# A two-layer graph network block on eight cores: another order on all engines, head weights turned on the chip, weights split in pieces, low parts waited for late, and no matmuls on zeros

## The diff under test

Calls of each engine come in another order, and most PSUM banks are renumbered. Besides:

- The transposed adjacency and the transposed head weights are no longer loaded. TensorE transposes both on the chip (4 and 16 transposes), and ScalarE copies the turned head weights out of PSUM. The attention columns are computed from them directly.
- The first weights arrive and are split in two halves, as are the head weights and the output weights; VectorE does one half of the head weights' low part.
- A product waits for the high part of its late operand only, runs two passes, then waits for the low part.
- The features carry +1, so that the ELU of a head needs no clip of its own: max(x+1, min(exp(x), 1)) - 1, with the -1 in the split that follows.
- Low parts, normalisations and biases are dealt out anew. GpSimd has 3 low parts of the hidden layer in place of 13.
- No matmul on zeros is issued.

```diff
-            sp.dma_start(wij[:, :, :, :], l0_wt).then_inc(wij_in, 16)
+            for f in range(DT):
+                sp.dma_start(wij[:, f], l0_wt[:, f]).then_inc(wij_in[f], 16)
             sp.dma_start(adj_i, adj.rearrange("(t p) m -> p t m", p=P)).then_inc(adj_in, 16)
-            sp.dma_start(adj_ti[:, :].rearrange("p (t n) -> p t n", t=NT), adj_t.rearrange("(t p) m -> p t m", p=P)).then_inc(adj_t_in, 16)
-            sp.dma_start(wv_t[:, :, :], w_heads_t.rearrange("h (t p) f -> p (h t) f", p=P)).then_inc(heads_t_in, 16)
...
-            def wv_low():
-                low(wv_s[1][:, :, :], wv, wv_s[0][:, :, :], wv_hi, 1, wv_lo)
+            def wv_low(f):
+                low(wv_s[1][:, f, :], wv[:, f, :], wv_s[0][:, f, :], wv_hi, f + 1, wv_lo)
...
-            def product(dst, terms):
-                passes = [(l[i], r[j]) for l, r in terms for i, j in ((0, 0), (0, 1), (1, 0))]
-                for n, (lhs, rhs) in enumerate(passes):
-                    last = nc.tensor.matmul(dst, lhs, rhs, start=(n == 0), stop=(n == len(passes) - 1))
+            def products(outs, late, ready, n):
+                first, second = [(0, 0), (0, 1) if late == "lhs" else (1, 0)], [(1, 0) if late == "lhs" else (0, 1)]
+                for step, orders in enumerate((first, second)):
+                    if step == 1:
+                        pe.wait_ge(ready, n)
+                    for k, (dst, fresh, terms) in enumerate(outs):
+                        passes = [(l[q], r[w]) for q, w in orders for l, r in terms]
+                        for m, (lhs, rhs) in enumerate(passes):
+                            closing = k == len(outs) - 1 or outs[k + 1][1]
+                            last = nc.tensor.matmul(dst, lhs, rhs, start=(fresh and step == 0 and m == 0),
+                                                    stop=(closing and step == 1 and m == len(passes) - 1))
...
+            def turn_adjacency():
+                pe.wait_ge(degrees, NT)
+                turn_over(tiles(BANK_AD), adj_f).then_inc(ad_psum, 1)
+            def turn_w(h):
+                pe.wait_ge(heads_in[h], 16)
+                for f in range(DT):
                     for o in range(DT):
+                        c = NF + h * D + o * P
+                        last = nc.tensor.transpose(tiles(BANK_WT[h])[:, o, f * P:(f + 1) * P], wv[:, f, c:c + P], ident[:, :])
+                last.then_inc(wt_psum, 1)
+            def head_columns(h):
+                pe.wait_ge(wt_kept, h + 1)
+                for f in range(DT):
+                    for o in range(DT):
+                        last = nc.tensor.matmul(head_column[:, h * DT + f, :], wv_t[:, h * DT + o, f * P:(f + 1) * P], a_h[:, h, o, :],
+                                                start=(o == 0), stop=(o == DT - 1))
...
-            warm_up(12, 0)
             turn_h1(0)
-            warm_up(7, 1)
+            turn_adjacency()
             first_products(0)
...
-            warm_up(3, 7)
...
-            warm_up(4, 2)
...
-            warm_up(2, 2)
             ffn_output(3)
-            warm_up(3, 2)
             ffn_output(4)
...
+            def keep_wt(h):
+                act.wait_ge(wt_psum, h + 1)
+                nc.scalar.activation(wv_t[:, h * DT:(h + 1) * DT, :], tiles(BANK_WT[h]), ACT.Copy).then_inc(wt_kept, 1)
...
-                nc.scalar.activation(wh_s[0][:, :, c * CW:(c + 1) * CW], pair(BANK_WH[c][b])[:, :, 0:CW], ACT.Copy).then_inc(wh_hi[c], 1)
+                nc.scalar.activation(wh_s[0][:, :, c * CW:(c + 1) * CW], pair(BANK_WH[c][b])[:, :, 0:CW], ACT.Copy, bias=1.0).then_inc(wh_hi[c], 1)
...
-                    last = nc.scalar.activation(p[h], tiles(BANK_PV[h][u]), ACT.Exp)
+                    last = nc.scalar.activation(p[h], tiles(BANK_PV[h][u]), ACT.Exp, bias=minus_one[:, :])
...
+                nc.vector.scalar_tensor_tensor(out=hh[h], in0=p[h], scalar=1.0, in1=tiles(BANK_PV[h][b]),
+                                               op0=ALU.min, op1=ALU.max).then_inc(hh_ready[h], 1)
```

More of the change, by code:

```diff
@@ L338, in _ @@
             rstd_1(3)
-            x_plus_bias(2)
             rstd_2(0)
-            wv_low()
+            wv_low(1)
+            rstd_2(1)
             x1_plus_beta(0)
+            wo_low(0)
             x_plus_bias(3)
+            normalise(0, 0)
+            normalise(2, 0)
+            x1_plus_beta(1)
+            rstd_2(2)
+            normalise(3, 0)
+            wo_low(1)
+            pt_low(2, 0)
+            normalise(0, 1)
+            ht_low(2, 0)
+            normalise(2, 1)
+            rstd_2(3)
             w1_low()
+            normalise(1, 1)
+            x1_plus_beta(2)
+            pt_low(1, 1)
             w2_low()
[L346 to L363, removed]
-            x1_plus_beta(3)
[L365 to L387, removed]
+            normalise(0, 2)
+            out_plus_b2(0)
+            pt_low(3, 2)
+            normalise(1, 3)
+            normalise(3, 3)
+            pt_low(1, 3)
+            normalise(2, 3)
+            pt_low(3, 3)
+            rstd_3(0)
+            out_plus_b2(1)
+            pt_low(2, 3)
+            hidden_low(1)
+            ht_low(1, 3)
+            ht_low(0, 3)
+            x1_plus_beta(3)
+            rstd_3(1)
             out_plus_b2(2)
-            rstd_3(1)
-            hidden_low(2)
             out_plus_b2(3)
@@ L420, in warm_up @@
                     nc.tensor.matmul(bank[:, k, :], zeros[:, 0:P], zeros[:, :], start=True, stop=True)
-            def head_rows():
-                pe.wait_ge(heads_t_in, 2 * 16)
-                for h in range(H):
-                    for o in range(DT):
[L427 to L436, removed]
+            def turn_adjacency():
+                pe.wait_ge(constants, CONST_IDENT)
+                pe.wait_ge(degrees, NT)
+                turn_over(tiles(BANK_AD), adj_f).then_inc(ad_psum, 1)
@@ L438, in turn_h1 @@
             def turn_h1(b):
                 pe.wait_ge(constants, CONST_IDENT)
-                pe.wait_ge(h_full, b + 1)
+                pe.wait_ge(h_full, NT * (b + 1))
                 turn_over(tiles(BANK_H1T[b]), h_f).then_inc(h1t_psum, 1)
             def first_products(b):
[L445 to L450, removed]
@@ L451, in first_products @@
-                last.then_inc(m_psum, 1)
-            def neighbour_sums(b):
[L455 to L461, removed]
+                pe.wait_ge(wij_hi, DT)
@@ new lines, in first_products @@
+                pe.wait_ge(wij_lo, DT)
+                pe.wait_ge(h1t_hi, b + 1)
+                outs = [(bank[:, BANK_M[b] + i, :], True,
+                         [(parts(h1t_s, slice(None), f, slice(i * P, (i + 1) * P)),
+                           tuple(q[:, f].rearrange("p s o -> p (s o)") for q in wij_s)) for f in range(DT)]) for i in range(NT)]
+                products(outs, "lhs", h1t_lo, b + 1).then_inc(m_psum, 1)
+            def neighbour_sums(b):
+                pe.wait_ge(ad_lo, 1)
+                pe.wait_ge(mj_hi, b + 1)
+                outs = [(tiles(BANK_X1[b])[:, i, :], i == 0,
+                         [(parts(ad_s, slice(None), j, slice(i * P, (i + 1) * P)),
+                           parts(mj_s, slice(None), j, slice(None))) for j in range(NT)]) for i in range(NT)]
+                products(outs, "rhs", mj_lo, b + 1).then_inc(x1_psum, 1)
@@ L463, in turn_h2 @@
             def turn_h2(b):
                 pe.wait_ge(constants, CONST_IDENT)
-                pe.wait_ge(h2_ready, b + 1)
+                pe.wait_ge(h2_ready, NT * (b + 1))
                 turn_over(tiles(BANK_H2T[b]), h2).then_inc(h2t_psum, 1)
             def features(c, b):
[L470 to L473, removed]
-                                   [(parts(h2t_s, slice(None), f, slice(i * P, (i + 1) * P)),
-                                     parts(wv_s, slice(None), f, slice(c * CW, (c + 1) * CW))) for f in range(DT)])
@@ L476, in features @@
-                last.then_inc(wh_psum[c], 1)
+                pe.wait_ge(wv_lo, DT)
+                pe.wait_ge(h2t_hi, b + 1)
+                outs = [(bank[:, BANK_WH[c][b] + i, 0:CW], True,
+                         [(parts(h2t_s, slice(None), f, slice(i * P, (i + 1) * P)),
+                           parts(wv_s, slice(None), f, slice(c * CW, (c + 1) * CW))) for f in range(DT)]) for i in range(NT)]
+                products(outs, "lhs", h2t_lo, b + 1).then_inc(wh_psum[c], 1)
             def rows_of(k, b):
@@ L535, in ffn_output @@
+                products(outs, "rhs", ot_lo, u + 1).then_inc(f_psum, 1)
             def ffn_output(u):
+                ts = unit(u)[1]
                 pe.wait_ge(ffn_lo, 2)
-                pe.wait_ge(f_lo, u + 1)
-                for i in unit(u)[1]:
-                    last = product(tiles(BANK_Y[u])[:, i, :], [(parts(ff_s, slice(None), f, slice(i * P, (i + 1) * P)),
-                                                                parts(w2_s, slice(None), f, slice(None))) for f in range(DT)])
@@ L541, in ffn_output @@
-                last.then_inc(y_psum, 1)
-            warm_up(12, 0)
```

(278 more changed lines are left out.)

799 lines of the change are left out of this document (334 added, 465 removed).

## What the kernel has to compute

```python
h = relu(layernorm(x))                                   # x: 32 x 256 x 256
x = x + deg * (h @ Wi.T + b) + adj @ (h @ Wj.T)          # deg: row sums of adj
h = relu(layernorm(x))
def gat(h, W, a):                                        # graph attention
    Wh = h @ W; e = leaky(Wh @ a1 + (Wh @ a2).T, 0.01)
    return softmax(where(adj > 0, e, -1e9)) @ Wh
h = concat([elu(gat(h, W_heads[k], a_heads[k])) for k in range(4)])   # 4 heads of 256
o = elu(gat(h, W_out, a_out))
y = relu(o @ w1 + b1) @ w2 + b2 + o
x = x + layernorm(y) * gamma + beta
```

## Where the time went without the edit

| what | before |
|---|---|
| time, median of 3 (lowest to highest) | 177.57 us (177.43 to 178.3) |
| profiled execution, its own time | 177.56 us |
| its span, slowest core (all cores) | 175.7 us (174.4 to 175.7) |
| busy: TensorE, VectorE, ScalarE, GpSimd | 149.2, 139.5, 113.4, 79.6 us |
| TensorE busy from 0 to 45 us | 32.4 us |
| TensorE busy from 45 to 60 us | 11.9 us |
| TensorE busy from 60 to 160 us | 96.9 us |
| TensorE busy from 160 to 175.7 us | 8.2 us |
| ELU clips, 128x512: on ScalarE, on VectorE | 8 of 0.724 us, 11 of 0.561 us |
| load of the transposed head weights | 1024 KB |
| load of the transposed adjacency | 256 KB |
| DMA rate in the first 30 us, by slice | 89 to 304 GB/s |

### Profiler output for the unedited kernel

The page is one execution under the profiler, slowest core; times in us unless marked ns, Lnnn a source line. Parts: engine busy times, 40 slices in busy tenths (PEclk is TensorE's granted clock), DMA queues, the critical chain, the costliest instruction groups (busy, mean ns, idle before and its releaser), DMA issues. The chain is left out here.

```text
span 175.7 us, 3245 instructions; the slowest of 8 cores (174.4 to 175.7 us)
## 1 busy us (share of the span) xinstructions
PE 149.2 (85%) x1008; PEld 130.6 (74%) x1008; DVE 139.5 (79%) x376; ACT 113.4 (65%) x265; POOL 79.6 (45%) x72
## 2 busy tenths in 40 slices
PE   7739849488929998999999998999999999996960
PEld 2316447286928987998999997998899999894940
DVE  1372679999999588767998678899949769998794
ACT  3231435533538879899989999999568693464420
POOL 1100648657562273853754556239304705224431
PEclk9987996969996999999999999999999999999996
DMA  4898998200000000000000000000000000100111
GB/s 89 240 259 202 285 304 89 33 0 0 0 0 2 4 0 2 0 4 0 2 2 4 0 0 2 4 0 2 4 0 0 0 0 4 45 16 0 63 60 60
DMA packets 7744, 7.81 MB, mean 44 GB/s; under 512 B 816, under 2 KB 7472, under 8 KB 7728
## 3 DMA queue, kind: packets, MB, share of 16 engines
q1 hardware_dynamic: 7728, 7.61, 17.3%
HBM read 6.56 MB, written 1.05 MB: 43 GB/s over the span
## 5 line engine op out<-in xcount | busy, mean ns | idle before, releaser
L255 POOL TENSOR_TENSOR ht_lo<-hh_all,ht_hi 128x512 fp32r<-128x512 f32 x13 | 17.2, 1325 | 16.0 <-ACT ht_hi L858 9.2
L818 ACT ACTIVATE p_all<-z_all,negm 128x256 f32<-128x256 f32 x40 | 20.0, 507 | 0.0
L516 PE MATMUL bank<-wo_hi,ht_hi 128*128 128x258 f32 x64 | 18.7, 292 | 0.0
L404 PE MATMUL bank<-pt_hi,wh_hi 128*128 128x256 f32 x64 | 18.6, 290 | 0.1
L313 POOL TENSOR_TENSOR p_all<-p_all,rinv 128x512 f32<-128x512 f32 x11 | 11.5, 1048 | 15.4 <-DVE rinv L1230 15.4
L807 ACT ACTIVATE z_all<-z_all,f 128x256 f32<-128x256 f32 x40 | 18.1, 511 | 0.5 <-DVE m L1204 0.5
L516 PE MATMUL bank<-wo_lo,ht_hi 128*128 128x258 f32 x64 | 18.1, 283 | 0.0
L516 PE MATMUL bank<-wo_hi,ht_lo 128*128 128x258 f32 x64 | 18.1, 283 | 0.0
L404 PE MATMUL bank<-pt_hi,wh_lo 128*128 128x256 f32 x64 | 18.0, 281 | 0.0
L404 PE MATMUL bank<-pt_lo,wh_hi 128*128 128x256 f32 x64 | 18.0, 281 | 0.0
L404 PE MATMUL bank<-wv_hi,h2t_hi 128*128 128x344 f32 x48 | 15.7, 327 | 0.8 <-DVE h2t_lo L1127 0.8
(11 more groups left out here) (136 smaller groups left out, 497.9 us busy)
## 6 DMA issues: line engine op xcount, KB each, us to landing
x_all<-in_x_dram SPq DMA_DIRECT2D x4, 256.0 KB, 7.9
p_all<-in_W_heads_t_dram SPq DMA_DIRECT2D x1, 1024.0 KB, 10.5
z_all<-in_L_gnn_W_heads_dram SPq DMA_DIRECT2D x4, 256.0 KB, 9.8
hh_all<-in_L_gnn_W_out_dram SPq DMA_DIRECT2D x1, 1024.0 KB, 8.3
out_dram<-x_all SPq DMA_DIRECT2D x3, 256.0 KB, 2.2
wij<-in_L_gnn_W_t_dram SPq DMA_DIRECT2D x1, 512.0 KB, 6.1
y_yg<-in_L_gnn_w_dram SPq DMA_DIRECT2D x2, 256.0 KB, 6.6
p_all<-in_adj_dram SPq DMA_DIRECT2D x1, 256.0 KB, 7.0
```

What stands on the lines that cost most here:

```text
L255: nc.gpsimd.tensor_tensor(dst, full, hi.bitcast(F32), ALU.subtract).then_inc(lo_done, 1)
L404: last = nc.tensor.matmul(dst, lhs, rhs, start=(n == 0), stop=(n == len(passes) - 1))
L516: last = nc.tensor.matmul(bank[:, BANK_L2[b] + i, 0:W2N], ht_s[q][:, k, i * P:(i + 1) * P], wo_s[r][:, k, :], start=(h == HEAD_ORDER[0] an ...
L818: last = nc.scalar.activation(p[h][:, i, :], z[h][:, i, :], ACT.Exp, bias=m, accum_out=rsum[h][:, b, i, :])
```

## On the chip

Faster: a run takes 10.4% less time than it did.

The kernel took 159.47 us (median of 4 runs, 158.94 to 160.18) against 177.94 us before in the same session: a ratio of 0.8964, 95% interval 0.8916 to 0.9012, or 18.5 us less.

What follows compares the result with a forecast made beforehand. It took TensorE as the limit from 60 to 160 us, with gains in the first 45 us, where VectorE is busy without a break. Sum: 177.6 - 9 (start) + 4 (middle) - 4 (idle, filler, clips) = about 168.5 us, range 162.5 to 176.

Steps and rivals of the forecast that it cites:

- TensorE's idle time, zeros and clips: Sum's last term: 4 us off for TensorE idle time, filler (matmuls on zeros) and clips on the path.
- The start, 8 to 10 us earlier: First 45 us: features, starting at 43.24 us, were expected 8 to 10 us earlier; counted as 9 us off.
- Loads landing about 5 us earlier: Start: two loads, 1.25 MB, go; at some 250 GB/s head weights and all behind them land about 5 us earlier.
- VectorE's standstill beside GpSimd's long subtraction: Start: halving long GpSimd subtractions, one half going to VectorE, should give back some 5 us of VectorE's stall.
- Products starting on the high part, about 0.7 us each where TensorE waits: Products begin on the high parts, about 0.7 us earlier each where TensorE waits; listed among the start's gains.
- Four microseconds given back in the middle: Middle: half the early gain given back, plus 4 us, as VectorE gets ten low parts and TensorE 20 transposes more.
- The fear behind the step: Middle: softmax latency and VectorE must keep up, with 10 us of low parts added and about 3.4 us of clips removed.
- Zeros worth about 1 us either way: The zeros, 11.0 us of TensorE, mostly filled idle time; at the end they may cost or save 1 us.
- The rival, a lower clock and a slower VectorE, 181 us: Without zeros the clock stays lower through start and tail, VectorE paces the middle: near 181 us; chance of slower 0.12.

## Afterwards

### Why the prediction was right in direction and too small in size

Predicted were 168.5 us (162.5 to 176), measured 159.47 us. The main cause of the 18.5 us is two parts of the change. Products that start on the high part of their last operand and wait for its low part only before the third matmul pass (late waits), in an order and a bank numbering made for it, are worth 11.2 us: with every product waiting for its low part first, the changed kernel took 170.63 us. Turning the head weights on the chip is worth 5.6 us against loading the turned copy at its old place in the queue: with that load put back the changed kernel took 165.06 us. With both undone it took 175.25 us, 1.9% under the kernel before, so the two are nearly separate and leave some 3 us for all the rest.

The prediction's sum took 9 us off for the start, added 4 us for the middle, and took 4 us off for TensorE's idle time, zeros and clips. By the two profiles 8.5 us went ahead of the first feature product, 2.4 us from there to the first softmax row, 7.0 us from there to the last matmul, and 0.4 us behind it.

- **The start, 8 to 10 us earlier: right in the sum, in its parts partly by luck.** The first feature product came 8.5 us earlier (43.24 to 34.71 us). Loads landing about 5 us earlier were the right size: one megabyte put back moved the features by 4.5 us. The other large part it saw in VectorE's standstill beside GpSimd's long subtraction, put at some 5 us; the runs show it in the late waits instead: with them undone the features started 3.6 us later, and with the load put back as well they started at 42.70 us, 0.5 us earlier than before, although VectorE no longer stood still ahead of them. In the kernel before, making GpSimd's two long subtractions wait moved the features by 1.3 us only; it took 4.5 us off the whole (173.95 us). No run put the long subtractions back into the changed kernel. The standstill itself was read rightly. The Trainium skill, page "SBUF — State Buffer", section "Who interferes with whom", says that a VectorE instruction with two SBUF inputs contends with a GpSimd instruction that reads SBUF, and that the later one waits for the whole of the first. The trace agrees: a VectorE instruction on two elements lasted 4.28 us beside a GpSimd one of 4.70 us, and 0.15 us without it.
- **Products starting on the high part, about 0.7 us each where TensorE waits: the term that was mis-sized.** It had no number of its own in the sum: part of it was in the start, and the rest at most in the 4 us for idle time, zeros and clips. It measured 11.2 us: with the late waits undone the features started 3.6 us later and the last matmul 11.0 us later. Before the change TensorE waited 10.0 us for low parts in products; after it, 0.3 us. But the mechanism is not the late wait by itself: given to 43 of 67 products of the old kernel, it changed nothing (178.25 us). In one of these the first two passes were through at 31 us, and the third waited 4.8 us, since the low part stood in VectorE's queue behind eight products for the second layer's columns. The first of these stood still beside GpSimd, but that alone is not the reason: with GpSimd made to wait as well, the kernel took 174.72 us, no better than with that alone (173.95 us). That a late wait pays where the low part follows its high part closely, and where the output bank is not the one being read, fits these runs but was not tested by itself. The other 24 products kept the early wait because of the old banks, so how much of the 11 us is order and how much is banks stays open.
- **Four microseconds given back in the middle: the step that failed.** The prediction counted 10 us of low parts onto VectorE and 3.4 us of clips off it, and let the middle grow by half of what the start won. From the first softmax row to the last matmul the kernel became 7.0 us shorter instead (117.3 to 110.2 us). Two things were wrong. VectorE's work in this stretch did not grow (97.6 us busy before, 96.0 after): its ten more low parts came to 6.5 us, not 10, and its clips fell by 4.8 us, not 3.4. And the late waits, not counted there, shorten just this stretch: with them undone it took 118.7 us. The fear behind the step was sound: one more VectorE pass of 0.6 us per head output cost 6.3 us (165.74 us).
- **Zeros worth about 1 us either way: right.** Left out of the kernel before, they changed nothing (ratio 1.0005, 0.9972 to 1.0038).
- **The rival, a lower clock and a slower VectorE, 181 us: did not come about.** The granted clock was 1.00 from 30 to 150 us, with TensorE busy 116.4 of these 120 us; ahead of that it was lower only from 20 to 30 us.

### What to carry to other kernels

When a product is split in high and low parts, let the matmul passes that need only the high part go first and wait for the low part after them; but look where the low part stands in its engine's queue and which bank the output takes: in the old order and banks of this kernel the late wait was worth nothing, in the new ones 11.2 us. Keep VectorE instructions with two SBUF operands, even the smallest, away from long GpSimd instructions: three waits and one exchanged call were worth 4.5 us here. A second, turned copy of a weight that must pass through the queue ahead of other loads can cost more than turning it on TensorE: 5.6 us here.

### What the runs showed of the hardware that was not expected

- TensorE's granted clock fell while the engine was busy. In the changed kernel it is 0.50, the lower of its two levels, from 24.1 to 29.4 us, with all 5.3 us busy, after 18.7 to 24.1 us in which TensorE was busy 5.16 of 5.4 us but ran mostly matmuls of two columns and single transposes. The first products of batch 1 then took 5.3 us (24.11 to 29.4 us) where those of batch 2, at 1.00, took 2.8 us. Whether the kernel would end earlier without these 2.5 us was not tried.
- The matmuls on zeros in the kernel before were worth nothing, although the clock followed them: without them it was 0.66 and 0.82 from 160 to 170 us in place of 1.00, and the time was the same. In the new order the clock keeps 1.00 from 30 us up to the last matmul without them.
- A VectorE instruction with a single SBUF operand stood still beside GpSimd too. Where a minimum over 512 elements was added to each head output, twelve of the 16 lasted 0.42 to 0.43 us, but four lasted 0.91 to 1.55 us. Each of the four began while a GpSimd instruction on 512 elements ran, and ended 0.3 us after it: one of them ran from 133.91 to 135.46 us, the GpSimd instruction from 133.89 to 135.18 us.
